# The adapter projection of a fused FFN computed per token pair, with two loads of x moved behind a gather

## The diff under test

A's high and low parts stand side by side in one stationary tile of one pair (64 columns high, 64 columns low), and the pair's 256 tokens stream through it as x high and then x low, so t comes out as two blocks of 64 rows, which are added. ScalarE copies the lower block out of PSUM, VectorE adds, then masks. The mask changes shape. The third and fourth x pieces of half 1, and W tile 1 behind them, are issued only when the gather of A has landed.

```diff
--- before.py
+++ after.py
@@ -76,10 +76,10 @@
 
         early = FT * row
         a_nat = at("a_nat", "act", [P, 2 * KT, P], F32, early)
-        a_hi = at("a_hi", "act", [P, 2, 2 * KT, NB // 2, R], F32R, early + 4096)
-        a_lo = at("a_lo", "act", [P, 2, 2 * KT, NB // 2, R], F32R, early + 8192)
+        a_st = at("a_st", "act", [P, KT * PAIRS, 2, 2, Q], F32R, early + 4096)
         t_val = at("t_val", "act", [P, 2, HALF], F32, early + 12288)
         t_hi = at("t_hi", "act", [P, 2, HALF], F32R, early + 16384)
+        t_low = at("t_low", "act", [P, 2, HALF], F32, early + 20480)
         late = early + 3 * FT * PT * 4 + 7 * PT * 4
         bd_nat = at("bd_nat", "act", [P, H], F32, late)
         small = late + 2048
@@ -168,8 +168,8 @@
         a_hied, a_loed, ad_hied, ad_loed = sem("a_hied"), sem("a_loed"), sem("ad_hied"), sem("ad_loed")
         b_hied, b_stacked, lo_rows_set = sem("b_hied"), sem("b_stacked"), sem("lo_rows_set")
         own_made, picked_made = sem("own_made"), sem("picked_made")
-        t_done, t_masked, t_hied, ts_hied, ts_loed = (
-            sem(n) for n in ("t_done", "t_masked", "t_hied", "ts_hied", "ts_loed"))
+        t_done, t_copied, t_summed, t_masked, t_hied, ts_hied, ts_loed = (
+            sem(n) for n in ("t_done", "t_copied", "t_summed", "t_masked", "t_hied", "ts_hied", "ts_loed"))
         gate_done, unit_done = sem("gate_done"), sem("unit_done")
         silu_done, act_done, act_hied, act_loed = (sem(n) for n in ("silu_done", "act_done", "act_hied", "act_loed"))
         td_done, td_copied, td_summed, td_masked, td_hied, td_loed = (
@@ -197,12 +197,8 @@
 
             return ap[:, h * NB // 2:(h + 1) * NB // 2, :, :].rearrange("p b c r -> p c b r")
 
-        def turned(ap, i):
-
-            return ap[:, :, KT * i:KT * (i + 1), :, :].rearrange("p h c b r -> p c h (b r)")
-
-        def from_bank(i):
-            return a_ps[i][:, :].rearrange("p (c h m) -> p c h m", c=KT, h=2)
+        def from_bank(g):
+            return a_ps[g][:, :].rearrange("p (c m) -> p c m", m=Q)
 
         def by_pair(ap):
             return ap.rearrange("p (a t) -> p a t", a=2)
@@ -225,8 +221,11 @@
             for k in range(1, KT):
                 load_x(0, k)
                 load_first(k)
-            for k in range(KT):
-                load_x(1, k)
+            load_x(1, 0)
+            load_x(1, 1)
+            sp.wait_ge(a_landed, 16)
+            load_x(1, 2)
+            load_x(1, 3)
             load_w(1)
             sp.wait_ge(b_landed[0], PAIRS * 16)
             load_w(2)
@@ -288,11 +287,12 @@
             nc.gpsimd.affine_select(out=own[:, :], in_=own[:, :], compare_op=ALU.is_ge, fill=0.0, base=R - 1,
                                     pattern=[[R, NB]], channel_multiplier=-1).then_inc(own_made, 1)
             pool.wait_ge(mask_made, 1)
-            nc.gpsimd.affine_select(out=mask[0:2 * Q, :], in_=mask[0:2 * Q, :], compare_op=ALU.is_ge, fill=0.0,
-                                    base=0, pattern=[[-R, 4], [0, T]], channel_multiplier=1).then_inc(mask_made, 1)
+            nc.gpsimd.affine_select(out=mask[0:Q, :], in_=mask[0:Q, :], compare_op=ALU.is_ge, fill=0.0,
+                                    base=0, pattern=[[0, 2], [-R, 2], [0, T]], channel_multiplier=1
+                                    ).then_inc(mask_made, 1)
             pool.wait_ge(mask_made, 2)
-            nc.gpsimd.affine_select(out=mask[0:2 * Q, :], in_=mask[0:2 * Q, :], compare_op=ALU.is_ge, fill=0.0,
-                                    base=R - 1, pattern=[[R, 4], [0, T]], channel_multiplier=-1
+            nc.gpsimd.affine_select(out=mask[0:Q, :], in_=mask[0:Q, :], compare_op=ALU.is_ge, fill=0.0,
+                                    base=R - 1, pattern=[[0, 2], [R, 2], [0, T]], channel_multiplier=-1
                                     ).then_inc(mask_made, 1)
             pool.wait_ge(ident_made, 1)
             nc.gpsimd.affine_select(out=ident[:, :], in_=ident[:, :], compare_op=ALU.not_equal, fill=1.0, base=0,
@@ -351,13 +351,14 @@
                 nc.scalar.copy(b_hi[0:KL, :, :], b_raw[0:KL, :, j, :]).then_inc(b_hied, 1)
 
             def t_part(h):
+                cols = slice(h * HALF, (h + 1) * HALF)
+                act.wait_ge(t_done, h + 1)
+                nc.scalar.copy(t_low[0:2 * Q, h, :], t_ps[h][2 * Q:P, :]).then_inc(t_copied, 1)
                 act.wait_ge(t_masked, h + 1)
-                nc.scalar.copy(t_hi[:, h, :], t_val[:, h, :]).then_inc(t_hied, 1)
-                for g in range(2):
-                    for p in range(2):
-                        last = nc.scalar.copy(t_stack[0:Q, g, h * HALF + p * PT:h * HALF + (p + 1) * PT],
-                                              t_val[(2 * g + p) * Q:(2 * g + p + 1) * Q, h, p * PT:(p + 1) * PT])
-                last.then_inc(ts_hied, 1)
+                nc.scalar.copy(t_stack[0:Q, 0, cols], t_val[0:Q, h, :])
+                nc.scalar.copy(t_hi[Q:2 * Q, h, :], t_val[Q:2 * Q, h, :]).then_inc(t_hied, 1)
+                nc.scalar.copy(t_stack[0:Q, 1, cols], t_val[Q:2 * Q, h, :])
+                nc.scalar.copy(t_stack[2 * Q:KL, 0, cols], t_val[0:Q, h, :]).then_inc(ts_hied, 1)
 
             def silu_part(u):
                 j, h, m = u // 2, u % 2, rows_of(u // 2)
@@ -390,7 +391,7 @@
                 if k == 1:
                     for i in range(2):
                         act.wait_ge(a_turned, i + 1)
-                        nc.scalar.copy(turned(a_hi, i), from_bank(i)).then_inc(a_hied, 1)
+                        nc.scalar.copy(a_st[:, :, 0, i, :], from_bank(i)).then_inc(a_hied, 1)
             w_part(1)
             t_part(0)
             b_part(0)
@@ -474,25 +475,20 @@
                                                op0=ALU.mult, op1=ALU.add).then_inc(b_stacked, 1)
 
             def t_part(h):
-                dve.wait_ge(t_done, h + 1)
-                nc.vector.tensor_tensor(t_val[:, h, :], t_ps[h][:, :], mask[:, :], ALU.mult).then_inc(t_masked, 1)
+                cols = slice(h * HALF, (h + 1) * HALF)
+                dve.wait_ge(t_copied, h + 1)
+                nc.vector.tensor_tensor(t_val[0:2 * Q, h, :], t_ps[h][0:2 * Q, :], t_low[0:2 * Q, h, :], ALU.add
+                                        ).then_inc(t_summed, 1)
+                dve.wait_ge(t_summed, h + 1)
+                nc.vector.tensor_tensor(t_val[0:2 * Q, h, :], t_val[0:2 * Q, h, :], mask[0:2 * Q, :], ALU.mult
+                                        ).then_inc(t_masked, 1)
                 dve.wait_ge(t_masked, h + 1)
-
-                def spot(p):
-                    return slice(h * HALF + p * PT, h * HALF + (p + 1) * PT)
-
-                for g in range(2):
-                    for p in range(2):
-                        nc.vector.tensor_copy(t_stack[2 * Q:KL, g, spot(p)],
-                                              t_val[(2 * g + p) * Q:(2 * g + p + 1) * Q, h, p * PT:(p + 1) * PT])
+                nc.vector.tensor_copy(t_stack[2 * Q:KL, 1, cols], t_val[Q:2 * Q, h, :])
                 dve.wait_ge(t_hied, h + 1)
-                for g in range(2):
-                    for p in range(2):
-                        block_of = slice((2 * g + p) * Q, (2 * g + p + 1) * Q)
-                        last = nc.vector.tensor_tensor(t_stack[Q:2 * Q, g, spot(p)],
-                                                       t_val[block_of, h, p * PT:(p + 1) * PT],
-                                                       t_hi[block_of, h, p * PT:(p + 1) * PT].bitcast(F32), SUB)
-                last.then_inc(ts_loed, 1)
+                nc.vector.tensor_tensor(t_stack[Q:2 * Q, 0, cols], t_val[0:Q, h, :], t_stack[0:Q, 0, cols].bitcast(F32),
+                                        SUB)
+                nc.vector.tensor_tensor(t_stack[Q:2 * Q, 1, cols], t_val[Q:2 * Q, h, :], t_hi[Q:2 * Q, h, :].bitcast(F32),
+                                        SUB).then_inc(ts_loed, 1)
 
             def up_part(u):
                 j, h, m = u // 2, u % 2, rows_of(u // 2)
@@ -518,7 +514,7 @@
 
             nc.vector.memset(silu[:, 0, 0:P], 0.0).then_inc(scratch_set, 1)
             nc.vector.memset(own[:, :], float(R)).then_inc(own_made, 1)
-            nc.vector.memset(mask[0:2 * Q, :], LORA_SCALE).then_inc(mask_made, 1)
+            nc.vector.memset(mask[0:Q, :], LORA_SCALE).then_inc(mask_made, 1)
             nc.vector.memset(ident[:, :], 0.0).then_inc(ident_made, 1)
             nc.vector.memset(lo_rows[0:2 * Q, :], 0.0).then_inc(lo_rows_set, 1)
             nc.vector.memset(lo_rows[2 * Q:KL, :], -1.0).then_inc(lo_rows_set, 1)
@@ -560,16 +556,17 @@
                 if k == 0:
                     number_rows()
             dve.wait_ge(mask_made, 3)
-            nc.vector.tensor_copy(mask[2 * Q:P, :], mask[0:2 * Q, :]).then_inc(mask_made, 1)
+            nc.vector.tensor_copy(mask[Q:2 * Q, :], mask[0:Q, :]).then_inc(mask_made, 1)
+            nc.vector.tensor_copy(mask[KL:P, 0:PT], mask[0:Q, 0:PT]).then_inc(mask_made, 1)
             for k in range(KT):
                 x_part(1, k)
```

(25 more changed lines are left out.)

## The program it belongs to

```python
def lora_add(base, inp, A, B):
    Ab = A[layer_idx][lora_indices]
    Bb = B[layer_idx][lora_indices]
    t = jnp.einsum('bri,bni->bnr', Ab, inp)
    return base + jnp.einsum('bor,bnr->bno', Bb, t) * SCALE
gate = lora_add(jnp.einsum('bnh,fh->bnf', x, W_gate), x, A_gate, B_gate)
up = lora_add(jnp.einsum('bnh,fh->bnf', x, W_up), x, A_up, B_up)
act = jax.nn.silu(gate) * up
down = lora_add(jnp.einsum('bnf,hf->bnh', act, W_down), act, A_down, B_down)
return x + ffn(down)       # ffn: int4 weights, dequantized, and a bias
```

## Where the time went without the edit

| what | value |
|---|---|
| time, median of 3 | 243.12 us |
| profiled execution: time, span | 243.67 us, 241.6 us |
| TensorE busy | 235.6 us, 97% of the span |
| VectorE, ScalarE, GpSimd busy | 100.8, 77.3, 46.7 us |
| granted TensorE clock | 1.0 in all slices |
| x pieces, 256 KB each, 8 issues: median from issue to landing | 5.7 us |
| W tiles, 512 KB each: median from issue to landing | 4.2 us (6.3 us for those issued before 26 us) |
| gather of A: issue to landing | 7.8 us, issued at 7.30 us |
| DMA traffic from 8 to 10, 10 to 12, 12 to 14, 18 to 20 us | 407, 417, 348, 103 GB/s |

### One profiled run, no edit

The page is one execution under the profiler, slowest core; times in us unless marked ns, Lnnn a source line. Parts: engine busy times, 40 slices in busy tenths (PEclk is TensorE's granted clock), DMA queues, the critical chain, the costliest instruction groups (busy, mean ns, idle before and its releaser), DMA issues.

```text
span 241.6 us, 2830 instructions
## 1 busy us (share of the span) xinstructions
PE 235.6 (97%) x1106; PEld 196.1 (81%) x1106; DVE 100.8 (42%) x153; ACT 77.3 (32%) x121; POOL 46.7 (19%) x49
## 2 busy tenths in 40 slices
PE   8969999999999999999999999999999999999995
PEld 7748888888888888888888877788888888888885
DVE  3839893843333344644444222148520711103222
ACT  5536671843222223533333222265300500000000
POOL 3677720000000000000000000001994000950000
PEclk9999999999999999999999999999999999999999
DMA  6997799185020203000000000195430003601232
GB/s 170 382 271 257 244 245 242 45 246 195 0 90 0 87 0 124 8 0 0 0 3 0 0 0 3 17 328 220 165 120 0 0 0 115 235 0 43 90 125 92
DMA packets 9164, 25.15 MB, mean 104 GB/s; under 512 B 1344, under 2 KB 2240, under 8 KB 8640
## 3 DMA queue, kind: packets, MB, share of 16 engines
q1 hardware_dynamic: 7408, 18.88, 22.6%
q0 software_dynamic: 1312, 5.83, 9.0%
q10 hardware_dynamic: 432, 0.27, 0.4%
HBM read 22.61 MB, written 2.10 MB: 102 GB/s over the span
## 4 chain that ended last, share of the span: by engine, by line
PE 93%; DMA 5%; DVE 1%; issue 0%; ACT 0%
PE gate_ps L702 21%; PE up_ps L702 21%; PE gate_ps L759 11%; PE up_ps L759 11%; PE gate_ps L792 4%; DMA a_nat<-in_a_gu,rows 3%; PE up_ps L792 3%; PE td_ps L687 2%; PE td_ps L792 2%; PE gate_ps L711 2%; PE up_ps L711 2%; PE up_ps L714 2%; PE gate_ps L714 2%; PE td_ps L727 2%; PE td_ps L725 2%; DMA x_raw<-in_x_t 1%
## 5 line engine op out<-in xcount | busy, mean ns | idle before, releaser
L504 DVE TENSOR_TENSOR actf<-up_ps,silu 128x512 f32<-128x512 f32 (+1 forms) x22 | 15.1, 688 | 61.5 <-ACT silu L367 61.5
L367 ACT ACTIVATE silu<-gate_ps 128x512 f32<-128x512 f32 (+1 forms) x22 | 13.1, 596 | 72.1 <-PE gate_ps L714 72.1
L322 POOL CAST wq_val<-wq_int 128x512 f32<-128x512 int32 x4 | 3.6, 910 | 136.5 <-DVE wl_lo L623 136.5
L702 PE MATMUL gate_ps<-xt_hi,w_hi 128*128 128x512 f32 (+1 forms) x80 | 21.7, 393 | 0.0
L702 PE MATMUL up_ps<-xt_hi,w_hi 128*128 128x512 f32 (+1 forms) x80 | 21.4, 389 | 0.0
L702 PE MATMUL up_ps<-xt_lo,w_hi 128*128 128x512 f32 (+1 forms) x80 | 21.4, 389 | 0.0
L702 PE MATMUL gate_ps<-xt_lo,w_hi 128*128 128x512 f32 (+1 forms) x80 | 21.4, 389 | 0.0
L702 PEld LDWEIGHTS gate_ps<-xt_hi,w_hi 128*128 128x128 f32 (+1 forms) x80 | 14.8, 185 | 3.6
L702 PEld LDWEIGHTS gate_ps<-xt_lo,w_hi 128*128 128x128 f32 (+1 forms) x80 | 14.8, 185 | 3.5
L702 PEld LDWEIGHTS up_ps<-xt_lo,w_hi 128*128 128x128 f32 (+1 forms) x80 | 14.8, 185 | 3.4
L702 PEld LDWEIGHTS up_ps<-xt_hi,w_hi 128*128 128x128 f32 (+1 forms) x80 | 14.8, 185 | 3.3
(11 more groups left out here) (154 smaller groups left out, 429.9 us busy)
## 6 DMA issues: line engine op xcount, KB each, us to landing
w_raw<-in_w_gu SPq DMA_DIRECT2D x10, 512.0 KB, 4.2
wd_raw<-in_w_dn SPq DMA_DIRECT2D x4, 640.0 KB, 4.1
x_raw<-in_x_t SPq DMA_DIRECT2D x8, 256.0 KB, 5.7
zs_in<-in_zs SPq DMA_DIRECT2D x4, 512.0 KB, 5.1
res<-in_x SPq DMA_DIRECT2D x8, 256.0 KB, 4.6
out_y<-res SPq DMA_DIRECT2D x7, 256.0 KB, 2.0
wq_int<-in_wq SPq DMA_DIRECT2D x1, 1024.0 KB, 5.0
wl_raw<-in_w_tail SPq DMA_DIRECT2D x4, 192.0 KB, 4.2
```

The costliest lines, as they stand in the source:

```text
L367: nc.scalar.activation(silu[0:m, h, :], gate_ps[u % 3][0:m, :], ACT.Silu).then_inc(silu_done, 1)
L504: nc.vector.tensor_tensor(actf[0:m, h, :], up_ps[u % 3][0:m, :], silu[0:m, h, :], ALU.mult).then_inc(act_done, 1)
L702: mm(ps[0:m, :], w[:, j % 2, k, g, 0:m], v[:, k, cols_of(h)], start=n + k == 0, stop=False)
```

## Timing with the edit

Slower: a run takes 1.5% more time than it did.

| | before | changed |
|---|---|---|
| time, median (4 runs each) | 243.3 us | 247.42 us |
| ratio, 95% interval | | 1.0151 [1.0109, 1.0194] |
| profiled execution: time, span | 243.67, 241.6 us | 248.08, 246.1 us |
| TensorE busy | 235.6 us | 236.6 us |
| mean granted TensorE clock | 1.0 | 0.986 |

What follows compares the result with a forecast made beforehand. The prediction took TensorE to bound the kernel, saving 3.4 us there, but the VectorE and ScalarE chain let only about 0.5 us be kept: 243.1 - 0.5 = 242.6 us, range 240.5 to 244.2 us.

Steps and rivals of the forecast that it cites:

- TensorE's own sum: TensorE ahead of the second hidden tile: -1.7 us projection, -2.0 us A's earlier landing, +0.3 us A's low part, -3.4 us together.
- 1.7 us for sixteen 256-column matmuls per half in place of twelve of 512: Projection of t on TensorE: 1.9 us per half instead of 2.8 us, both halves giving back 1.7 us.
- 2.0 us for A's earlier landing: TensorE's 2.29 us idle for A's gather: with 1 MB of x and W held back, A lands about 2 us sooner.
- 0.3 us for the wait for A's low part: First projection on TensorE: A's low part done after about 2.6 us, matmuls between fill 2.3 us, 0.3 us lost.
- That the chain on VectorE and ScalarE, which makes t and b_stack, sets the time, and not TensorE: Second-tile adapter matmuls wait for this chain, starting at 31.7 us at best instead of 32.14: only about 0.5 us kept.
- The landing of W tile 1 near 17.4 us: W tile 1, behind A and two x pieces, lands near 17.4 us; its low part is done at 19.7 us, 0.5 us earlier.
- The stated way to a slower end: W tile 1 landing after 19 us: chain from 21.3 to 33.3 us, 1.2 us behind 32.14 us, kernel 244.3 us.
- About 0.7 us more per half for the new t: VectorE and ScalarE chain: two full-width dependent VectorE steps instead of one and 512-column ScalarE copies, about 0.7 us more per half.
- the prediction's own sum: Chain from W tile 1's low part, 19.7 + 2 x 6.0 = 31.7 us, against 32.14 us before; time 243.1 - 0.5 = 242.6 us.

## Looking back

### Why the prediction was wrong

The main cause: the held loads landed late, W tile 1 last of them, and t waits behind them. The change holds two x pieces and W tile 1 until the gather of A has landed; W tile 1 then landed at 21.6 us, and ScalarE and VectorE, which take their work in program order, take it ahead of t, so the chain that makes t and B for the adapter matmuls began at 23.84 us instead of 20.52 us. With t of half 0 put ahead of W tile 1 on both engines, and nothing else changed, the kernel took 244.5 us instead of 247.4. The x pieces count too: with W tile 1 issued ahead of the wait and only the two x pieces held, the kernel still took 246.2 us. The second cause is the longer chain of the new t, 12.6 us instead of 10.5: it alone, with no load held, made the kernel 0.8% slower (245.65 us), the hold alone 1.0% (246.5 us). In the profiled executions, which took 244.6 and 246.6 us against 243.7 us before, the hold is the larger part.

Point by point:

- *TensorE's own sum.* The prediction had 1.7 us for sixteen 256-column matmuls per half in place of twelve of 512. The new matmuls are spaced 0.12 us as forecast: after the first, the groups of four of half 0 begin at 15.72, 16.20 and 16.68 us, so a half takes 1.9 us instead of 2.7. It had 2.0 us for A's earlier landing: the whole wait of 2.29 us went, since A landed at 12.2 us instead of 15.1. It had 0.3 us for the wait for A's low part: 0.27 us. It left out the 0.69 us that TensorE now waits for the first held x piece. The three terms were right within 0.3 us, but none of this reached the end of the kernel.
- *That the chain on VectorE and ScalarE, which makes t and b_stack, sets the time, and not TensorE.* Right. The adapter matmuls of the second tile began 0.17 us after that chain's end, and their delay of 4.45 us is the growth of the span, 4.5 us.
- *The landing of W tile 1 near 17.4 us.* This is the step that failed, by 4.2 us. The prediction gave no working for it; it is about when W tile 1 was in before (ScalarE took it at 17.89 us), and the only rate named, for A, was some 400 GB/s. In the changed kernel only the first of the two held x pieces was in by then, at 17.35 us. The last x piece ahead of the hold is in by 9.8 us, when ScalarE takes it, and from there until A has landed only gathers are in flight. From 8 to 12 us the kernel before moved 412 GB/s, the changed one 248 (below), which leaves 4 x 164 = 656 KB to be moved later; from 12 to 21 us it then ran at 264 to 272 GB/s, at which 656 KB are an estimated 2.4 us. The rest, some 1.8 us, was not taken apart; that the lower rate accounts for it is likely but not shown. With W tile 1 issued ahead of the wait the DMA engines moved 404 GB/s from 8 to 12 us, and ScalarE took it without waiting at 19.71 us. So the hold did more than reorder the transfers: it left the DMA engines short of work. The stated way to a slower end was this one, a landing after 19 us, at 244.3 us; the landing was later still.
- *About 0.7 us more per half for the new t.* It was 1.05 us: 6.33 us instead of 5.27 to 5.29. ScalarE copies four blocks of 32x512 at 0.63 us each in a row ahead of B (2.5 us), and VectorE stands idle 0.86 and 0.96 us in each half for them. With one of the copies given to VectorE, and no load held, the halves took 5.8 and 5.7 us and the kernel 243.9 us instead of 245.65.
- With the two sizes that were measured, the prediction's own sum gives 23.8 + 2 x 6.3 = 36.4 us for the end of the chain, 4.3 us behind 32.14 us, and 243.1 + 4.3 = 247.4 us: the median measured. That it fits to a tenth is partly luck, as the four times run from 247.3 to 248.1 us.

The granted clock costs a few tenths at most. TensorE stood idle for 4.71 us, from 25.5 to 30.2 us; within that time the granted clock fell to half (the 1.2 GHz level), and it was 0.50 from 28 to 33 us. The stretch from the first adapter matmul to unit 3 took 7.3 us instead of 5.35. That looks like 2 us lost, but with 18 filler matmuls in the idle time the clock stayed full and the kernel took 247.0 us: TensorE waited 0.98 us for b_stack instead of running slowly towards it. The Trainium skill (TensorE: Matmul & The Clock Gate, section "HAM oscillation — how this bites in real kernels") says that a wait between bursts of matmuls can throttle the clock, so that the next burst starts cold; the trace agrees that it fell, and shows that here the fall was hidden.

The windows of before, then of the changed kernel; the last column is GB/s:

```profile
8.00:12.00 4.00, 4.00 (x18) 3.08 (x17) 3.48 (x7) 2.67 (x6) 3.08 (x4) 1.00 1.05 412
12.00:17.00 5.00, 2.71 (x16) 2.09 (x16) 0.82 (x2) 1.11 (x3) 3.78 (x5) 1.00 1.05 303
17.00:21.00 4.00, 4.00 (x19) 3.27 (x19) 3.69 (x6) 1.95 (x3) 3.39 (x3) 1.00 0.54 152
```

```profile
8.00:12.00 4.00, 4.00 (x19) 3.29 (x18) 3.86 (x8) 2.17 (x4) 3.39 (x3) 1.00 0.82 248
12.00:17.00 5.00, 4.74 (x32) 4.00 (x31) 1.29 (x2) 1.07 (x2) 3.78 (x5) 1.00 0.91 264
17.00:21.00 4.00, 3.31 (x16) 2.32 (x15) 1.38 (x2) 1.24 (x2) 2.92 (x4) 1.00 0.99 272
```

### What to carry to other kernels

Before you hold a transfer back so that another lands sooner, ask what the queue moves in the meantime, and follow each held transfer to the engine that takes it and to what stands behind it in that engine's program order: A's gather gained 2.9 us, and the held loads cost the chain behind them 3.3 us. A saving on the engine that is 97% busy is worth nothing while a chain of two other engines, each under half busy, sets when it may go on; add up that chain first, by landmarks (last transfer in, each half, end), and a shorter matmul phase second. A stretch at half clock is charged only if the engine arrives late because of it.

### What the runs showed of the hardware

- With few plain transfers in flight, gathers left the DMA engines well below the rate that they had beside plain loads: 248 GB/s from 8 to 12 us in the changed kernel, against 412 GB/s before. From 17 to 21 us they were busy 0.99 of the time and moved 272 GB/s, so a high busy share is no sign of bandwidth. The Trainium skill (DMA: Bandwidth & Descriptors, section "Issuing engines are not separate DMA queues") says that all issuing engines' transfers interleave on the same 16 DMA engines; the trace agrees, with A's gather landing after 4.9 us instead of 7.8 once the plain loads ahead of it were held.
- The clock also fell after shorter idle times: in the kernel with the held loads alone it was 0.50 from 30 to 32 us after TensorE had stood idle 2.45 us, and in the changed kernel with W tile 1 not held 0.50 from 30 to 32 us after 2.10 us, while in the kernel before 2.29 us of idle time left it at 1.0. So the length of the idle time alone did not decide it. Executions of one and the same kernel differ too: those of the kernel before at a mean clock of 1.0 took 242.9 to 243.8 us, those at 0.993 took 244.4 to 245.3 us. The kernel with no loads held had both, 244.65 us at 1.0 and 245.6 to 246.5 us near 0.993, and its median lies 1 us above its profiled execution. Not in every kernel does the time go with the mean clock: with t of half 0 ahead of W tile 1, one execution at 1.0 took 245.8 us and one at 0.993 took 244.5 us.
- On ScalarE a copy of 32x512 took as long as one of 128x512 did before (0.62 us each), so four copies of 32x512 cost four times one of 128x512.
